# Attention over long contexts: three rotating PSUM banks, straight-line code, and the second pair of search pieces between the halves of the weighted-value product

## The edit

The two search banks and the spare bank become three rooms, which all users (pieces P and the smaller work) take in turn in the order of the program; each waits until the user three places before it has been read out. Of the four pieces that a step of the first attention has, the second pair goes between the two halves of the weighted-value product, and the smaller work of a step's end goes behind that product; in the second attention a step has no second pair. The search runs five steps ahead instead of three, and the maxima are turned in step 7 instead of step 9; a few other places change. The engine loops give way to straight-line code, so batch numbers are constants and the no-operations (`apart`) beside waits on registers are gone.

```diff
-        where = {("V", 0): (0, 1), ("V", 1): (1, 1), ("F", 0): (1, 0), ("V", 2): (2, 1), ("F", 1): (2, 0),
-                 ("T", 0): (3, 1), ("K", 0): (4, 1), ("T", 1): (5, 1), ("K", 1): (6, 1), ("T", 2): (7, 1), ("K", 2): (8, 1),
-                 ("A", 0): (9, 0), ("M", 0): (9, 1)}
+        where = {("V", 0): (0, 1), ("F", 0): (1, 0), ("V", 1): (1, 1), ("F", 1): (2, 0), ("V", 2): (2, 1),
+                 ("T", 0): (3, 1), ("K", 0): (4, 1), ("T", 1): (5, 1), ("K", 1): (6, 1), ("M", 0): (7, 0), ("T", 2): (7, 1),
+                 ("K", 2): (8, 1), ("A", 0): (9, 1)}
...
-                 ("K", 0): (7, 1), ("K", 1): (8, 1), ("A", 0): (9, 0), ("M", 0): (9, 1), ("K", 2): (10, 1)}
+                 ("M", 0): (7, 0), ("K", 0): (7, 1), ("K", 1): (8, 1), ("K", 2): (9, 1), ("A", 0): (10, 1)}
...
-    AHEAD = 3
+    AHEAD = 5
...
+    order = [("P", 0, p) for p in range(L.pieces)] + [("M", 0, 0)] + [("P", 1, p) for p in range(early)]
+    for n in range(B):
+        for t in range(NKT):
+            order += searched(n, t, 0) + at_step(n, t, 0) + searched(n, t, 1) + at_step(n, t, 1)
+    order += [(kind, B - 1, i) for kind, i in turnaround]
+    rooms = [spare_ps[:, :], max_ps[0][:, :], max_ps[1][:, :]]
+    place_of = {user: k for k, user in enumerate(order)}
...
+            def wait_for_room(user):
+
+                k = place_of[user]
+                if k >= len(rooms):
+                    pe.wait_ge(*drained(order[k - len(rooms)]))
...
                     r, third, c, i, _ = piece(p)
                     rows = slice(HALF * r, HALF * r + KROWS)
                     if not L.masked:
-                        at_least(pe, s_red, at.n * L.pieces + p - 1)
-                    nc.tensor.matmul(max_ps[r][0:PIECE, 0:TK], qstack[at.slot][rows, c, PIECE * i:PIECE * (i + 1)],
-                                     kstack[at.slot][rows, c, TK * third:TK * third + TK],
+                        wait_for_room(("P", n, p))
+                    nc.tensor.matmul(room(("P", n, p))[0:PIECE, 0:TK], qstack[n % SLOTS][rows, c, PIECE * i:PIECE * (i + 1)],
+                                     kstack[n % SLOTS][rows, c, TK * third:TK * third + TK],
                                      start=not L.masked, stop=True, skip_group_check=True).then_inc(s_piece, 1)
...
+            for n in range(B):
                 for t in range(NKT):
                     for h in range(H):
-                        scores(at, t, h)
-                    search(searched(at, t, 0))
-                    step_uses(t, 0)
+                        scores(n, t, h)
+                    search(searched(n, t, 0))
+                    for user in at_step(n, t, 0):
+                        use(user)
                     for i in range(2):
                         if t:
-                            weigh(at, t - 1, i)
-                        elif has_f:
-                            weigh(at.plus(-1), LAST, i)
-                    step_uses(t, 1)
-                    search(searched(at, t, 1))
+                            weigh(n, t - 1, i)
+                        elif n:
+                            weigh(n - 1, LAST, i)
+                        if i == 0:
+                            search(searched(n, t, 1))
+                    for user in at_step(n, t, 1):
+                        use(user)
```

More of the change, by code:

```diff
@@ L559, in attend @@
[L559 to L596, removed]
@@ L598, in searched, with at_step @@
-    def searched(at, t, k):
+    LEAD = {"T": 3, "K": 3, "V": 2, "M": 1, "F": -1, "A": -1}
+    def at_step(n, t, side):
+        return [(kind, n + LEAD[kind], i) for (kind, i), place in where.items()
+                if place == (t, side) and 0 <= n + LEAD[kind] < B]
+    def searched(n, t, k):
         if 2 * k >= per_step:
@@ L603, in searched, with room, drained @@
         d, place = (1, early + t * per_step) if t < NKT - AHEAD else (2, (t - NKT + AHEAD) * per_step)
-        if isinstance(at.n, int) and at.n + d >= B:
-            return []
-        return [(at.plus(d), place + 2 * k + r) for r in range(2)]
+        return [("P", n + d, place + 2 * k + r) for r in range(2)] if n + d < B else []
+    order = [("P", 0, p) for p in range(L.pieces)] + [("M", 0, 0)] + [("P", 1, p) for p in range(early)]
[5 more added lines that the diff above has]
+    place_of = {user: k for k, user in enumerate(order)}
+    spare_count = {user: k for k, user in enumerate(first_preps + [user for user in order if user[0] != "P"])}
+    def room(user):
+        if user in place_of:
+            return rooms[place_of[user] % len(rooms)]
+        return first_banks[first_preps.index(user) % len(first_banks)]
+    def drained(user):
+        kind, n, i = user
+        if kind == "T":
+            return s_cl, NTHIRD * n + i + 1
+        if kind == "K":
+            return s_kl, NTHIRD * n + i + 1
+        return {"V": (s_v, NTHIRD * n + i + 1), "M": (s_mr, n + 1), "P": (s_red, n * L.pieces + i + 1),
+                "F": (s_turned, n * L.uses_f + i + 1), "A": (s_at, n + 1)}[kind]
     def piece(p):
@@ L673, in fill_m, with next_context, next_mask @@
                             u = (i * 2 + r) * PAIRS
[L674 to L679, removed]
+                            sp.dma_start(qstack[n % SLOTS][row:row + 1, :, PIECE * i:PIECE * (i + 1)],
+                                         max_rows[u:u + PAIRS, part, 0:PIECE]).then_inc(s_mrow[n % SLOTS], 16)
+            def next_context(n):
+                if n >= B:
                     return
                 if L.masked:
[L682 to L686, removed]
+                    sp.wait_ge(s_v, NTHIRD * n)
+                load_context(sp, T, L, n)
+            def next_mask(n):
                 if L.masked:
-                    sp.wait_ge(s_big, at.n)
-                    apart(sp)
-                    load_mask(sp, T, L, at.n)
+                    sp.wait_ge(s_big, n)
+                    load_mask(sp, T, L, n)
             def prologue():
-                load_q(At(0, 0))
+                load_q(0)
                 constant_rows()
@@ L696, in prologue @@
                     if not L.masked:
-                        store_context(At(0, n))
+                        store_context(n)
                     if n < 2 or not L.masked:
-                        next_context(At(0, n + 1))
-                    store_k(At(0, n))
+                        next_context(n + 1)
+                    store_k(n)
                     if n < 2:
[L702 to L712, removed]
-                    if L.masked:
[L714 to L723, removed]
+                        fill_k(n)
+                        load_q(n + 1)
+                        next_mask(n + 1)
+                fill_m(0)
+            prologue()
+            for n in range(B):
+                if n + 2 < B:
+                    fill_k(n + 2)
+                if n + 3 < B:
+                    load_q(n + 3)
+                    next_mask(n + 3)
+                    if L.masked:
+                        next_context(n + 3)
+                if n + 1 < B:
+                    fill_m(n + 1)
+                if n + 3 < B:
+                    if not L.masked:
+                        store_context(n + 3)
+                        next_context(n + 4)
+                    store_k(n + 3)
         s_chain = sem(L.name + "_normalisation_chain")
@@ L737, in _, with prepare @@
             rows = HALF + KROWS
[L739 to L742, removed]
+            def prepare(n):
+                at_least(pool, s_scores, (n - 2) * NKT * H)
+                pool.wait_ge(s_qr, Q_INC * (n + 1))
                 nc.gpsimd.tensor_tensor(
-                    qstack[at.slot][0:rows, :, :].rearrange("r c (h q) -> r c h q", q=SQ),
+                    qstack[n % SLOTS][0:rows, :, :].rearrange("r c (h q) -> r c h q", q=SQ),
                     qrows[0:rows, :, :].unsqueeze(2).to_broadcast([rows, PAIRS, L.group_heads, SQ]),
@@ L790, in finish, with use @@
                                             small["bv1"][0:SQ, :], ALU.add).then_inc(s_attn, 1)
-            def body(at, base, uses, has_f, has_m, has_v, has_k):
-                if has_v:
-                    prepare(at.plus(2))
-                if has_f:
-                    finish(at.n)
-            iterations(pool, body, prologue, lambda before: finish(B))
+            prepare(0)
+            prepare(1)
+            for n in range(B):
+                if n + 2 < B:
+                    prepare(n + 2)
+                if n:
+                    finish(n)
+            finish(B)
         @block.tensor
         def _(pe):
-            def use(at, kind, i, before, spare_ps=spare_ps):
-                if before:
-                    pe.wait_ge(*copied_out(*before))
-                p = batch_of(at, kind)
+            def wait_for_room(user):
+                k = place_of[user]
+                if k >= len(rooms):
+                    pe.wait_ge(*drained(order[k - len(rooms)]))
+            def use(user):
+                kind, n, i = user
+                spare_ps = room(user)
```

(122 more changed lines are left out.)

182 lines of the change are left out of this document (70 added, 112 removed).

## The program it belongs to

```python
# layer 0: two softmaxes, subtracted
a1 = _sdpa(q1, k1, v)
a2 = _sdpa(q2, k2, v)
attn = a1 - lam * a2
attn = attn * jax.lax.rsqrt(jnp.mean(attn * attn, axis=-1, keepdims=True) + EPS)
...
# layer 1: masked softmax
scores = jnp.einsum('bhqd,bhkd->bhqk', q, k) / jnp.sqrt(jnp.float32(HD))
scores = jnp.where(mask[:, None, :, :], jnp.finfo(scores.dtype).min, scores)
attn = jax.nn.softmax(scores, axis=-1)
...
x = x + jnp.tanh(g_xattn[0]) * _L0_xattn_ref(_layernorm(x, axis=-1), ctx_1024, ...)
x = x + jnp.tanh(g_ffn[0]) * _L0_ffn_ref(_layernorm(x, axis=-1), ...)
x = x + jnp.tanh(g_xattn[1]) * _L1_xattn_ref(_layernorm(x, axis=-1), ctx_1024, ctx_1024, mask, ...)
x = x + jnp.tanh(g_ffn[1]) * _L1_ffn_ref(_layernorm(x, axis=-1), ...)
```

## Baseline

| what | value |
|---|---|
| time, median of 3 runs | 3105.83 us (3080.14 to 3107.75) |
| the profiled execution's own time | 3091.24 us |
| its span | 3089.1 us |
| PE busy | 2599.1 us (84%) |
| DVE busy | 1867.6 us (60%) |
| ACT busy | 1492.5 us (48%) |
| granted TensorE clock, 700 to 1000 us (first attention) | 0.83 |
| granted TensorE clock, 2400 to 2600 us (second attention) | 0.96 |

### Profiler output for the unedited kernel

One profiled execution on the slowest core, in us unless ns is written; L12 is line 12 of the kernel. 1 busy time (PEld: TensorE's weight loads), 2 busy tenths in 40 slices (PEclk: granted clock), 3 DMA queues, 4 the chain that ended last, 5 costly groups with the idle time before them and its releaser, 6 DMA issues. The chain is left out here.

```text
span 3089.1 us, 76525 instructions
## 1 busy us (share of the span) xinstructions
PE 2599.1 (84%) x28024; PEld 1440.9 (47%) x28024; DVE 1867.6 (60%) x3261; ACT 1492.5 (48%) x2101; POOL 611.8 (20%) x734
## 2 busy tenths in 40 slices
PE   3789888889888988888888696798888899889798
PEld 2244444444444444444444375355555555455466
DVE  3676767666766576656667254465555565556454
ACT  2155555555555555555555432255555555555432
POOL 3011111111211111111111334122121221212122
PEclk7597889787888798878888798699999999999899
DMA  4424232323232323232421101554544545455100
GB/s 103 82 57 83 57 82 63 76 61 79 61 78 63 77 63 77 62 78 57 83 57 27 40 27 39 103 115 94 99 95 98 105 97 106 93 100 102 42 1 12
DMA packets 152975, 223.14 MB, mean 72 GB/s; under 512 B 45156, under 2 KB 102116, under 8 KB 152132
## 3 DMA queue, kind: packets, MB, share of 16 engines
q1 hardware_dynamic: 152644, 218.29, 33.3%
HBM read 141.39 MB, written 76.48 MB: 71 GB/s over the span
## 5 line engine op out<-in xcount | busy, mean ns | idle before, releaser
L1065 DVE TENSOR_REDUCE max_part<-max_ps 112x1 f32<-112x500 f32 x2304 | 1445.9, 672 | 830.0 <-PE max_ps L865 828.6
L989 ACT ACTIVATE probs<-score_ps 125x896 f32<-125x896 f32 x1152 | 1013.4, 915 | 609.8 <-PE score_ps L884 609.2
L865 PE MATMUL max_ps<-kstack,qstack 48*112 48x500 f16 x2304 | 741.3, 455 | 154.3 <-DVE max_part L1065 149.7
L900 PE MATMUL acc_ps<-probs,vext 125*32 125x224 f32 (+1 forms) x12288 | 682.0, 344 | 0.9 <-ACT probs L989 0.9
L884 PE MATMUL score_ps<-qstack,kstack 50*125 50x224 f16 (+1 forms) x6144 | 415.9, 257 | 85.0 <-DMA qstack<-max_rows 44.6
L900 PEld LDWEIGHTS acc_ps<-probs,vext 125*32 125x32 f32 x12288 | 315.6, 116 | 296.5 <-issue 250.8
L884 PEld LDWEIGHTS score_ps<-qstack,kstack 50*125 50x125 f16 x6144 | 368.3, 147 | 158.4 <-issue 84.4
L865 PEld LDWEIGHTS max_ps<-kstack,qstack 48*112 48x112 f16 x2304 | 217.1, 134 | 478.9 <-DVE max_part L1065 440.5
L743 POOL TENSOR_TENSOR qstack<-qrows,wide 112x896 f16<-112x896 f16 (+1 forms) x64 | 83.6, 1306 | 1208.2 <-PE score_ps L884 1108.5
L769 POOL TENSOR_TENSOR heads_out<-turned,rden 56x64 f32<-56x64 f32 x192 | 55.3, 288 | 1012.6 <-DVE rden L1057 1002.5
L857 PE MATMUL max_ps<-kstack 56*112 56x500 f16 x768 | 209.1, 403 | 10.8 <-DVE max_part L1065 5.6
(11 more groups left out here) (158 smaller groups left out, 1960.5 us busy)
## 6 DMA issues: line engine op xcount, KB each, us to landing
kstack<-k_parts SPq DMA_DIRECT2D x384, 187.5 KB, 6.0
k_parts<-khl SPq DMA_DIRECT2D x128, 375.0 KB, 3.2
ctx_in<-in_ctx SPq DMA_DIRECT2D x32, 750.0 KB
context_parts<-ctxT SPq DMA_DIRECT2D x32, 750.0 KB, 4.7
ctxT<-context_parts SPq DMA_DIRECT2D x32, 750.0 KB, 6.3
qrows<-q_parts SPq DMA_DIRECT2D x384, 7.0 KB, 6.8
qstack<-max_rows SPq DMA_DIRECT2D x384, 0.9 KB
mask_in<-in_mask SPq DMA_DIRECT2D x64, 82.0 KB
```

The source lines that it names most:

```text
L865: nc.tensor.matmul(max_ps[r][0:PIECE, 0:TK], qstack[at.slot][rows, c, PIECE * i:PIECE * (i + 1)], kstack[at.slot][rows, c, TK * third:TK * ...
L900: last = nc.tensor.matmul(acc_ps[32 * j:32 * j + 32, TT * S * i:TT * S * (i + 1)].rearrange("p (s c) -> p s c", s=S), vext[at.slot][:, t, ...
L989: nc.scalar.activation(probs[t % 2][:, 896 * h:896 * h + 896].rearrange("k (b c) -> k b c", b=2), score_ps[(t * H + h) % 2][0:KT, :, 0:448 ...
L1065: nc.vector.reduce_max(max_part[0:PIECE, u, third:third + 1], max_ps[r][0:PIECE, 0:TK], AX.X).then_inc(s_red, 1)
```

## A guess before measuring

The prediction took TensorE and VectorE waiting for each other to bound the first attention. Its 111 us from steps, 44.6 us from the scores' wait and 10 us summed to 166 us: 2940 us, stated as 2950 us, range 2870 to 3050 us.

## Timing with the edit

The kernel now needs 14.8% less time.

The changed kernel takes 2634.63 us, median of 10 runs (2625.63 to 2641.58), against 3092.88 us before, median of 10 (3062.42 to 3108.59). The ratio is 0.8522, 95% interval 0.8491 to 0.8553. The profiled execution's span went from 3089.1 to 2630.7 us, 458.4 us less.

A forecast was written before the change was run, and what follows sets the result against it.

The forecast's parts named there:

- The saving in a step: First attention, six of twelve steps without key or transpose work: 0.58 us each, 3.5 us a batch, 111 us over 32 batches.
- a way to lose: Serial chain 0.5 us longer idles TensorE, clock stays at its lower level longer: near 3200 us; chance of slower 0.06.
- The steps with key and transpose work: First attention, six steps: no gain, as VectorE must drain that work before reducing the next pair.
- the chain that the prediction summed to 3.66 us: Steps with smaller work: product, ScalarE, drain, reduce, piece and half the weighted values in series, against 3.75 us before.
- The second pair between the halves: First attention: half the weighted-value product ahead of the second pair, with a third bank, lets both products start together.
- The wait of the scores for the maxima: Scores waiting for their rows, 44.6 us in all, should go, as the maxima are turned about two steps earlier.
- The engine loops: Instructions that the loops drop were called off the path, with no gain counted.
- The second attention: Stage with one pair of search pieces a step: estimated gain 10 us.

## Afterwards

### Why the prediction was wrong

The direction was right; the gain was almost three times the 156 us forecast. Of the profile's 458.4 us, 314.8 came in the first attention, where the prediction had 111 us from steps and 45 us from a wait, and 122.2 us in the second, where it had 10 us.

**The main cause** of the measured outcome is that search pieces and smaller work share three PSUM banks in turn, together with an order in which both pairs of search pieces stand ahead of the smaller work at their step's end. Neither does it alone. With the new order and separate banks (two for pieces, one for the rest) the kernel took 2947.6 us. With the three banks in turn and the old order it took 3124.8 us, more than the 3081.1 us of the kernel before beside it. Moving in that kernel nothing but the second pair ahead of the smaller work gave 2764.1 us, 361 us less. Adding the earlier search and maxima and the new places gave 2570.1 us, another 194 us less, and the change as made took 2634.6 us. The reason shows in the trace: with the old order the banks were taken in another order than VectorE reads them out, and TensorE stood 1.55 us in each step with key work, because the next pair took over the bank of the smaller work, which VectorE reads last.

**The saving in a step was mis-sized**, and this is the step of the prediction that failed. It gave 0.58 us to each of six steps a batch, the difference of a pair run one after the other and a pair run together, both at the lower clock, and it let the clock stay as it was. By the starts of their scores those six steps took 29.2 us in a batch of the kernel before and 19.0 us after, 1.7 us less a step. Rows of the kernel before part this in two. A step without smaller work took 4.26 us where TensorE's granted clock was 0.50, and 3.25 us in the few batches where it was still 1.00 there; after the change it takes 2.44 us at 1.00. Of those 1.82 us, 0.81 came at an unchanged clock, 0.55 of them the two waits for VectorE, which is about the forecast, and 1.01 are the clock, which the prediction put at nothing. Before, four of the six steps ran at 1.2 GHz for all or most of their time; after, all run at 2.4 GHz, and the granted clock of the first attention went from 0.83 to 1.00. That filling TensorE's waits lifts the clock was shown apart from the waits: six repeated score products a step (0.29 us of work), on the old order in straight-line code, raised it from 0.85 to 0.94, and the kernel went from 3013.6 to 2973.3 us in spite of the added work. The prediction had the clock only as a way to lose.

The clock alone can give back only a part of that, though, as long as the maxima are turned late. Where it was still 1.00 at a batch's end in the kernel before, the scores of the next batch waited 3.50 us for their maxima, against 0.36 us in a batch at the lower clock; and with the repeated products these waits grew from 38.4 to 91.3 us in all. The banks are worth much at an unchanged clock: with separate banks and the new order, batches that passed wholly at 1.00 took 46.0 us, and with the three banks in turn 40.9 us, so this alone is 5.1 of the 10.2 us that a batch of the first attention gained. How the clock, the order and the straight-line code share the other half is open.

**The steps with key and transpose work** were to gain nothing, and did: a step with key work took 3.75 us before and 3.70 us after, by the chain that the prediction summed to 3.66 us.

**The second pair between the halves** was taken for a part of what lets a pair start together. That was wrong: with the pair put behind the whole product, the kernel took 2570.1 us, 65 us less than the change, as the half product is a link of the chain in the steps with key work, which take 3.42 us without it. What the pair needs is to stand ahead of the smaller work at the step's end.

**The wait of the scores for the maxima** was to go, 45 us, and went. But with faster steps it would have grown: with the search, the maxima and the places left as they were and the rest of the fast kernel, it summed to 77.1 us, 2.43 us at the turn shown, and the clock fell behind it. So the three together guarded 194 us, far more than the 45 us that the profile before showed; how much of that is the maxima's alone no run shows.

**The engine loops** were called off the path. Made straight-line alone, the kernel went from 3083.4 to 3013.6 us. In the kernel before TensorE stood 69.5 us ahead of score products without waiting for anything that the profile shows, 4.24 and 2.55 us of it at one turn of the loop in the second attention; in straight-line code 3.9 us are left.

**The second attention** was given 10 us and gave 122.2 us: 48.3 us of it came with the straight-line code alone. The rest, 73.9 us, needed the banks and the order together: its 31 batches took 847.0 us in straight-line code, 837.4 us with the new places and separate banks, 833.4 us with the three banks in turn and the old places, and 773.2 us with both.

### What to carry to other kernels

Banks in a fixed turn are worth as much as the order of their users: let them be taken in the order in which they are read out, so that no user waits for a bank that is read last. The Trainium skill advises that independent matmul groups rotate through different PSUM banks (Perfetto Trace Analysis, "Optimizing Tensor Performance", "Matmuls"); here that rule alone took 3124.8 us and with the right order 2570.1 us, so both have to be planned together. And when a wait of TensorE is removed in a stretch whose granted clock is at its lower level, size the gain at both levels, as the steps may come back at the higher one, and look for the wait that faster steps run into next: here it was that for the maxima, 0.36 us at the lower clock and 3.50 us at the higher one in the two batches compared.

### What the runs showed of the hardware that was not expected

Added work made a kernel faster: six more products a step on TensorE, 0.29 us at the higher clock, with the granted clock going from 0.85 to 0.94 and the time from 3013.6 to 2973.3 us. A turn of an engine loop left TensorE without work for 4.24 and then 2.55 us, and removing the loops was worth some 70 us in all.
